# A macaron layer with linear attention: output projection as float32r passes over 512 columns, earlier norm pieces and key exp, another bank for pair 5, filled ends

**Profiler page.** One profiled execution on the slowest core, in us unless ns is written; L12 is line 12 of the kernel. 1 busy time (PEld: TensorE's weight loads), 2 busy tenths in 40 slices (PEclk: granted clock), 3 DMA queues, 4 the chain that ended last, 5 costly groups with the idle time before them and its releaser, 6 DMA issues.

```text
span 553.8 us, 19519 instructions
## 1 busy us (share of the span) xinstructions
PE 519.7 (94%) x8545; PEld 448.9 (81%) x8545; DVE 399.9 (72%) x1100; ACT 295.1 (53%) x577; POOL 74.3 (13%) x113
## 2 busy tenths in 40 slices
PE   3889799999999999999999999999999999999995
PEld 2677678977899788997889888898889987898894
DVE  5688776777687776778687776877768685667654
ACT  3556555556545565554754555545654547555341
POOL 4102002010220111201130101301112010101022
PEclk9999999999999999999999999999999999999999
DMA  6100000000000000000000000000000000000001
GB/s 199 33 3 22 2 2 3 21 2 3 1 22 2 2 21 1 23 2 22 1 2 21 4 21 1 11 12 3 21 2 2 3 11 13 1 2 4 21 1 39
DMA packets 12004, 8.13 MB, mean 15 GB/s; under 512 B 1552, under 2 KB 11408, under 8 KB 11920
## 3 DMA queue, kind: packets, MB, share of 16 engines
q1 hardware_dynamic: 7392, 4.79, 3.1%
q10 hardware_dynamic: 4528, 2.10, 1.4%
HBM read 4.79 MB, written 2.10 MB: 12 GB/s over the span
## 4 chain that ended last, share of the span: by engine, by line
PE 76%; DVE 13%; ACT 5%; issue 4%; POOL 1%; DMA 0%; SPq 0%; ACTq 0%; DVEq 0%; POOLq 0%
PE avs L605 10%; PE mx L396 9%; PE pr_q L438 7%; PE sc L571 7%; PE pr_k L438 6%; PE ks L529 5%; PE sc L438 4%; PE pr_k L536 4%; PE mx L421 4%; PE avs L588 4%; PE avs L438 4%; DVE probs L1019 3%; DVE kT L1003 2%; PE ks L553 2%; DVE state L1013 2%
## 5 line engine op out<-in xcount | busy, mean ns | idle before, releaser
L1019 DVE TENSOR_TENSOR probs<-sc,causal 128x512 f32<-128x512 f32 x128 | 82.1, 683 | 8.9 <-PE sc L571 8.8
L1003 DVE SCALAR_TENSOR_TENSOR kT<-e_k,r_k 128x512 f32<-128x512 f32 x64 | 44.1, 689 | 43.7 <-ACT r_k L833 43.7
L605 PE MATMUL avs<-v_aug,probs 128*64 128x65 f32 x2048 | 73.8, 225 | 0.0
L1003 DVE SCALAR_TENSOR_TENSOR qT<-e_q,r_q 128x512 f32<-128x512 f32 x64 | 44.0, 687 | 36.5 <-ACT r_q L840 36.2
L605 PEld LDWEIGHTS avs<-v_aug,probs 128*64 128x64 f32 x2048 | 64.9, 138 | 4.4
L839 ACT ACTIVATE e_q<-pr_q 128x512 f32<-128x512 f32 x64 | 38.4, 600 | 42.0 <-PE pr_q L438 42.0
L571 PE MATMUL sc<-qT,kT 64*64 64x128 f32 (+1 forms) x2048 | 59.3, 253 | 0.0
L396 PE MATMUL mx<-wo_sb,oT 128*128 128x128 f32 x448 | 59.2, 275 | 0.0
L857 ACT ACTIVATE state<-ks 128x65 f32<-128x65 f32 x64 | 14.5, 227 | 82.7 <-PE ks L553 82.6
L571 PEld LDWEIGHTS sc<-qT,kT 64*64 64x64 f32 x2048 | 48.7, 133 | 9.8 <-issue 6.3
L396 PEld LDWEIGHTS mx<-wo_sb,oT 128*128 128x128 f32 x448 | 55.0, 192 | 0.6
(11 more groups left out here) (193 smaller groups left out, 1037.8 us busy)
## 6 DMA issues: line engine op xcount, KB each, us to landing
x_in<-in_L_attn_x ACTq DMA_DIRECT2D x15, 64.0 KB, 2.3
x_in<-in_L_attn_x ACTq DMA_DIRECT2D x7, 128.0 KB
out<-x SPq DMA_DIRECT2D x7, 128.0 KB, 1.8
out<-x SPq DMA_DIRECT2D x14, 64.0 KB, 2.1
w_raw<-in_L_attn_Wv SPq DMA_DIRECT2D x1, 512.0 KB, 4.3
w_raw<-in_L_attn_Wk SPq DMA_DIRECT2D x1, 512.0 KB, 4.9
w_raw<-in_L_attn_Wq SPq DMA_DIRECT2D x1, 512.0 KB, 5.7
wo_sb<-in_L_attn_Wo SPq DMA_DIRECT2D x1, 512.0 KB, 7.0
```

The costliest lines, as they stand in the source:

```text
L605: last = pe.matmul(av_rows[r, e, c, 0:HEAD + 1], probs[:, p % 2, e, c, r], v_aug[:, c, p, e, 0:HEAD + 1], start=False, stop=(c == NC - 1), ...
L1003: dve.scalar_tensor_tensor(to[:, p % 3, :], e[:], 1.0, r[:], ALU.min, ALU.add).then_inc(phi_set, 1)
L1019: dve.tensor_tensor(probs[:, p % 2, e, :, :].rearrange("p (m n) t -> p m n t", n=2), sc[e][:].rearrange("p (m n t) -> p m n t", n=2, t=P), ...
```

**Old kernel.**

- time, median of 3 (lowest to highest): 554.85 us (554.37 to 555.12)
- profiled execution: time, span: 555.49 us, 553.8 us
- TensorE busy (share of the span): 519.7 us (94%)
- VectorE busy: 399.9 us (72%)
- ScalarE busy: 295.1 us (53%)
- GpSimd busy: 74.3 us (13%)
- chain that ended last: TensorE, VectorE, ScalarE, issue: 76%, 13%, 5%, 4%

**Computes.**

```python
x = x + 0.5 * layernorm(x) @ sign(weight).T
y = layernorm(x)                                   # no gain, no bias
h = layernorm(y) * ln1_g + ln1_b
Q, K, V = elu(h @ Wq) + 1, elu(h @ Wk) + 1, h @ Wv
S, z = cumsum over t of K_t V_t^T, cumsum over t of K_t
out = (Q_t S_t) / max(Q_t z_t, 1e-6)               # 16 heads of 64, side by side: 1024
y = y + out @ Wo                                   # Wo is 1024 x 128
y = y + gelu((layernorm(y) * ln2_g + ln2_b) @ Wf1) @ Wf2
x = x + y
x = x + 0.5 * layernorm(x) @ sign(weight).T
```

**Change tried.** The output projection keeps the weights stationary and makes three float32r passes over 512 tokens for each pair; its result comes out transposed, is copied by ScalarE (`yT`) and turned back by four transposes in a further use of `mx` ("wo_T"). For the passes ScalarE copies each output pair twice (`oT_hi`, and `oT`, now two buffers), and GpSimd subtracts the low part (`oT_lo`). Pair 5 is turned into the key bank `pr_k` and no longer into `ks`. On ScalarE the key exp goes ahead of the copy of the outputs. On VectorE the ln2 statistics move ahead of the query phi of step 5, and the ln2 normalisation and the MLP's statistics move too. The loads of x move from ScalarE's queue to SyncE's. Transposes of the identity into an unused bank stand in the head and before the last FFN. The turned chunks of a batch are 2 and 3 and no longer 1 and 3, with the orders of scores and mask to match; `x1_all` and `y0_all` keep four batches.

```diff
@@ GpSimd
+            def low_out(b, p):
+                pool.wait_ge(oT_set, b * NP + p + 1)
+                pool.tensor_tensor(oT_lo[:, p, :], oT[:, p % 2, :], oT_hi[:, p, :].bitcast(F32), ALU.subtract) \
+                    .then_inc(oT_lo_set, 1)
...
+                for p in range(NP):
+                    if p == 0 and late is not None:
+                        inverse_root("ffn2", late + 1)
+                    if p == ffn1_slot(turn) and a is not None:
+                        second_inverse_root(a + 2)
+                        inverse_root("in", a + 2)
+                    if p == 5 and c is not None:
+                        inverse_root("ln2", c + 1)
+                    if p >= 2:
+                        low_out(b, p - 2)
@@ TensorE
+        def turned_to(p):
+            return pr_k if p == NP - 3 else ks
...
-                for c in range(NC):
-                    last = pe.matmul(mx[:, c * P:(c + 1) * P], oT[:, p, c * P:(c + 1) * P], wo_sb[:, p, :],
-                                     start=(p == 0 and c == 0), stop=(p == NP - 1), skip_group_check=True)
+                pe.wait_ge(oT_lo_set, turn.back * NP + p + 1)
+                last = out_passes(mx, p)
...
+            def out_passes(to, p):
+
+                pe.matmul(to[:], wo_hi[:, p, :], oT_hi[:, p, :], start=(p == 0), stop=False)
+                pe.matmul(to[:], wo_lo[:, p, :], oT_hi[:, p, :], start=False, stop=False)
+                return pe.matmul(to[:], wo_hi[:, p, :], oT_lo[:, p, :], start=False, stop=(p == NP - 1))
+
+            def turn_y(turn):
+
+                mx_free(turn, "wo_T")
+                for c in range(NC):
+                    last = pe.transpose(mx[:, c * P:(c + 1) * P], yT[:, c * P:(c + 1) * P], ident[:])
+                last.then_inc(mx_filled, 1)
...
             def turn_out(b, p):
 
-                if p >= NP - 2:
+                if p == NP - 3:
+                    pe.wait_ge(k_rows_set, b * NP + NP)
+                elif p == NP - 2:
+                    pe.wait_ge(state_set, (b * NP + NP) * (NC - 2))
+                elif p == NP - 1:
                     pe.wait_ge(oT_set, b * NP + p)
-                if p < NP - 1:
-                    pe.wait_ge(state_set, (b * NP + min(p + 2, NP - 1) + 1) * (NC - 2))
+                else:
+                    pe.wait_ge(state_set, (b * NP + p + 3) * (NC - 2))
                 pe.wait_ge(out_rows_set, b * NP + (p + 1))
                 for c in range(NC):
-                    last = pe.transpose(ks[:, c * P:(c + 1) * P], o_rows[:, c, :], ident[:])
+                    last = pe.transpose(turned_to(p)[:, c * P:(c + 1) * P], o_rows[:, c, :], ident[:])
...
-                for c in range(NC):
-                    for h in ((0, 1), (1, 0))[c % 2]:
+                for c in (0, 2, 1, 3):
+                    for h in ((0, 1), (1, 0))[c // NH]:
...
-                elif 2 <= p <= 5 and turn.back is not None:
+                elif 2 <= p <= 4 and turn.back is not None:
                     out_projection(turn, 2 * p - 3)
+                elif p == 5 and turn.back is not None:
+                    turn_y(turn)
...
+            def slot_of_passes(turn, p):
+
+                if 1 <= p <= 4 and turn.back is not None:
+                    out_projection(turn, 2 * p - 2)
+                if p == 4 and turn.back is not None:
+                    out_projection(turn, 7)
...
-                elif 1 <= p <= 4 and turn.back is not None:
-                    out_projection(turn, 2 * p - 2)
...
-                    if p == 0 or p == NP - 1:
-                        slot_a(turn, p)
+                    if p == 0 and turn.late is not None:
+                        mlp_down(turn, range(NC - 1))
                     if p + 1 < NP:
                         turn_k(b, p + 1)
-                    if 0 < p < NP - 1:
-                        slot_a(turn, p)
+                    slot_a(turn, p)
                     if p + 1 < NP:
                         project_q(b, p + 1)
                     if p + 2 < NP:
                         project_k(b, p + 2)
-                    if p >= 2:
+                    slot_of_passes(turn, p)
+                    late_turn = p == NP - 1 and turn.late is None
+                    if p >= 2 and not late_turn:
                         turn_out(b, p - 2)
                     slot_b(turn, p)
 
                     scores(b, p)
+                    if late_turn:
+                        turn_out(b, p - 2)
...
+            def keep_busy(n):
+
+                for _ in range(n):
+                    pe.transpose(av[1][:, 0:P], ident[:], ident[:])
+
+            keep_busy(11)
             for g in range(2):
                 pe.wait_ge(rows_set["ffn1"], (g + 1) * NH)
                 turned_half((pr_k, pr_q)[g], rows["ffn1"], g).then_inc(head_rows_turned, 1)
+                keep_busy(1)
...
+            keep_busy(11)
             for g in range(2):
                 pe.wait_ge(rows_set["ln1"], (g + 1) * NH)
                 turned_half((mx, ks)[g], rows["ln1"], g).then_inc(head_xn_turned, 1)
+                keep_busy(3)
...
             sign_ffn(tail, "ffn2")
+            keep_busy(12)
@@ ScalarE
-                act.activation(oT[:, p, :], ks[:], ACT.Copy).then_inc(oT_set, 1)
+                act.activation(oT_hi[:, p, :], turned_to(p)[:], ACT.Copy)
+                if b * NP + p >= 2:
+                    act.wait_ge(oT_lo_set, b * NP + p - 1)
+                act.activation(oT[:, p % 2, :], turned_to(p)[:], ACT.Copy).then_inc(oT_set, 1)
...
                         exp_q(b, p + 1)
+                    if p + 2 < NP:
+                        exp_k(b, p + 2)
                     if p >= 2:
                         copy_out(b, p - 2)
-                    if p + 2 < NP:
-                        exp_k(b, p + 2)
...
+                    if p == 4 and turn.back is not None:
+                        copy_from_mx(turn, "wo", yT)
@@ VectorE
                     elif p == 5 and c is not None:
                         attention_residual(turn)
+                        ln2_statistics(turn)
...
                         phi(b, p + 1, "q")
-                    if p == 5 and c is not None:
-                        ln2_statistics(turn)
+                    if p == 6 and c is not None:
+                        if a is not None:
+                            dve.wait_ge(mx_filled, turn.mx("xn_T"))
+                        normalise("ln2", c + 1, y1, rows["ln2"])
                     if p + 2 < NP:
                         phi(b, p + 2, "k")
+                    if p == 0 and late is not None:
+                        mlp_residual_statistics(turn)
                     mask(b, p)
```

More of the change, by code:

```diff
@@ L32 @@
 LARGEST = float(np.finfo(np.float32).max)
-USES_OF_MX = ["mlp_T", "gelu0", "gelu1", "gelu2", "gelu3", "wf2", "ffn1_T", "ffn1", "wo", "ffn2_T", "xn_T", "ffn2"]
+USES_OF_MX = ["mlp_T", "gelu0", "gelu1", "gelu2", "gelu3", "wf2", "ffn1_T", "ffn1", "wo", "wo_T", "ffn2_T", "xn_T", "ffn2"]
 FRONT = ["ffn1_T", "ffn1", "xn_T"]
-BACK = ["wo"]
+BACK = ["wo", "wo_T"]
 class Turn:
@@ L73, in macaron_kernel @@
     NH = NC // 2
+    KEPT = 4
     HALF = [slice(g * NH * P, (g + 1) * NH * P) for g in range(2)]
@@ L88, in token_parts @@
             d, s = dram.rearrange("(c p) d -> p c d", p=P), sbuf
[L89 to L92, removed]
+            plain, turned = slice(first, min(last, NH)), slice(max(first, NH), last)
+            parts = []
+            if first < NH:
+                parts.append((d[:, plain, :], s[:, plain, :]))
+            if last > NH:
+                parts += [(d[0:HEAD, turned, :], s[HEAD:P, turned, :]), (d[HEAD:P, turned, :], s[0:HEAD, turned, :])]
+            return parts
         ident = sb("ident", [P, P])
@@ L101, in macaron_kernel @@
         w_lo = sb("w_lo", [P, 3, HD], F32R)
-        wo_sb = sb("wo_sb", [P, NP, D])
+        wo_raw = sb("wo_raw", [P, NP, D])
+        wo_hi = sb("wo_hi", [P, NP, D], F32R)
+        wo_lo = sb("wo_lo", [P, NP, D], F32R)
         wf1_hi = sb("wf1_hi", [P, F], F32R)
@@ L108, in macaron_kernel @@
         half_signT = sb("half_signT", [P, D])
-        x1_all = sb("x1_all", [P, B, T])
-        y0_all = sb("y0_all", [P, B, T])
+        x1_all = sb("x1_all", [P, KEPT, T])
+        y0_all = sb("y0_all", [P, KEPT, T])
         x_in = sb("x_in", [P, NC, D])
@@ L151, in macaron_kernel @@
         o_rows = sb("o_rows", [P, NC, P])
-        oT = sb("oT", [P, NP, T])
+        oT = sb("oT", [P, 2, T])
+        oT_hi = sb("oT_hi", [P, NP, T], F32R)
+        oT_lo = sb("oT_lo", [P, NP, T], F32R)
+        yT = sb("yT", [P, T])
         pr_k, pr_q = bank("pr_k"), bank("pr_q")
@@ L226, in macaron_kernel @@
         oT_set = sem("oT_set")
+        oT_lo_set = sem("oT_lo_set")
+        wo_hi_set, wo_lo_set = sem("wo_hi_set"), sem("wo_lo_set")
+        tail_oT_lo_set, tail_yT_set, tail_yT_turned = sem("tail_oT_lo_set"), sem("tail_yT_set"), sem("tail_yT_turned")
+        tail_oT_hi_set = sem("tail_oT_hi_set")
         x3_stored = sem("x3_stored")
+        def turned_to(p):
```

(149 more changed lines are left out.)

20 lines of the change are left out of this document (7 added, 13 removed).

**Effect.** Change in run time: -0.65%.

The changed kernel takes 551.57 us (median of 9 runs, 550.39 to 553.08) against 554.96 us for the kernel before on the same chip: 3.4 us less, a ratio of 0.9935 with a 95% interval from 0.9917 to 0.9953. Forecast were 543 us, in a range from 534 to 552. The profiled execution has a span of 549.6 us, 4.2 less than before.

A forecast was written before the change was run, and what follows sets the result against it. TensorE was taken to set the time in steady turns; 554.85 less 6 (projection), 6 (waits) and 2 (head), plus 3 (second copy), gave 543.9 us, rounded down to 543, range 534 to 552.

The forecast's parts named there:

- TensorE sets the time, so work taken off it counts: Steady turns: TensorE is busy 63.78 of 65 us, so work or waits taken off it count almost in full.
- The output projection as passes saves 0.9 us a turn, the turning of y included: Output projection: eight pairs cost 5.5 us as passes plus 0.36 for transposes, against 6.8; 6 us in seven turns.
- Moving the norm pieces and the key exp ahead frees about 6 us of waits: TensorE's 13.0 us of waits for state: moving ln2 statistics and key exp ahead should free about 6 us.
- The freed wait of step 5 counts almost in full: Steady turn: TensorE's wait for state, 0.94 us, where ln2 statistics delay the mask; freeing it counts almost in full.
- The subtraction on GpSimd fits into idle time: GpSimd: the new subtraction, 1.30 us judged by its residual sum, fits into that engine's idle time.
- The second ScalarE copy of a pair costs 3 us by holding the bank: ScalarE: the second copy, 0.60 us, keeps the ks bank longer; some 0.4 us in one step a turn, 3 us.
- The strongest other side of the forecast: Second copy holds up the next keys_values in five of eight pairs, all eight batches: 24 us back, about 565 us.
- Filling the head gives 2 us: Head: passes start every 0.43 us until 21.36 us, later every 0.23; filling should give 2 us.
- The tail is even: Tail: its output chain gets longer and its passes shorter, taken as even.

**Why the forecast had the direction and under a third of the size.**

The kernel became 3.4 us faster, 551.57 against 554.96 us; forecast were 12 us. The main cause of the shortfall is that two pieces of the norms were moved ahead of a mask on VectorE, where they delay what TensorE waits for next, and that one of them, the ln2 normalisation, there runs into GpSimd's new subtraction. With the ln2 normalisation of step 6 and the MLP's statistics of step 0 put back into their old places, and all else as changed, the kernel took 538.11 us, a ratio of 0.9684 (0.9662 to 0.9705). So these two moves cost some 13 us of a change that is worth 17.7 without them (538.11 against 555.78 us on the same chip). More than half of that is the meeting with GpSimd: with the subtraction held off until the mask was done, and nothing put back, the kernel took 544.31 us, 7.3 less; with the normalisation put back and nothing else, 542.39 us, only 1.9 less than that.

- *TensorE sets the time, so work taken off it counts.* It does where no new wait takes it up. In that kernel with both pieces back a turn took 63.22 us with TensorE busy for 62.52; before the change 65.20 with 63.98. In the changed kernel TensorE was busy for 63.00, one microsecond less, and the turn took 65.36.
- *The output projection as passes saves 0.9 us a turn, the turning of y included.* Right: TensorE's busy time fell by 0.98 us a turn, and the four steps that hold all but one pair of it became 1.00 us shorter, with passes 0.23 us apart and 0.35 us for the turning.
- *Moving the norm pieces and the key exp ahead frees about 6 us of waits.* This is the step that failed. It counted the one piece that left the stretch between query phi and mask, the ln2 statistics of step 5, and passed over the two that came into such a stretch. TensorE's wait for VectorE's state sums did fall, from 13.0 to 0.9 us. But the ln2 normalisation, put ahead of the mask of step 6, brought 9.4 us of waits for the divided output of pair 5, and with it alone put back the kernel took 542.39 us. The MLP's statistics, put ahead of the mask of step 0, held the residual that frees the shared bank, 0.52 us of wait for the first pass in each of five turns; with them alone put back it took 548.10 us. The diff showed both moves, and in the timeline before TensorE already waited 0.18 us for VectorE ahead of the turning of pair 5: there was no room for 1.1 us more in that chain. The forecast put this wait, too, down to the ln2 statistics, but the mask ahead of it had waited 0.91 us for TensorE's own scores. In place of the 6 us gained stand some 3 us lost, an estimate: the span fell by 4.2 us, with 2.15 gained in the head, seven turns at 1.0 for the projection, and 1.9 lost in the tail. The new bank for pair 5 and the new orders are in that remainder; no run took them out alone.
- *The freed wait of step 5 counts almost in full.* Not in the changed kernel: with the ln2 statistics put back behind the query phi it took 551.78 us. Step 5 got 0.79 us longer and step 6 0.71 us shorter. In this kernel one VectorE chain ends at pair 5, whatever TensorE does before, so to shorten TensorE's earlier wait only made the later one longer. Whether the move helps once the normalisation is out of the way was not tried.
- *The subtraction on GpSimd fits into idle time.* This failed too, and it is the largest single loss. It fits on GpSimd, but not beside VectorE. Where it ran at the same time as the normalisation, the four pieces took 2.07 us in place of 1.11. Held until the mask was done, and nothing else changed, it let them take 1.11 again, and the kernel took 544.31 us: 0.96 us in each of seven turns. The Trainium skill's page "SBUF — State Buffer", in its section on the two separate sides, calls the pair of ports that VectorE and GpSimd share an exclusive lock, held for a whole instruction, and not a split of bandwidth. The trace agrees: one piece took up to 1.31 us, as long as the subtraction, while the median of the 28 stayed at 0.34. That it is the ports, no run here shows by itself. The trace of the kernel before had such a meeting in its tail: of four equal pieces of a normalisation two took 0.60 us, and the two that ran beside GpSimd's residual sum (533.86 to 535.27 us) took 1.43:

```profile
532.70 0.60 DVE L992 TENSOR_SCALAR kT<-r_q,moments_ln,rstd_ln 128x128 f32<-128x128 f32 x2
533.91 1.43 DVE L992 TENSOR_SCALAR kT<-r_q,moments_ln,rstd_ln 128x128 f32<-128x128 f32 x2 [0.61 <-POOL rstd_ln L305]
```

- *The second ScalarE copy of a pair costs 3 us by holding the bank.* It did not: in the changed kernel no wait of TensorE's matmuls is put down to that bank's copies. The copies do harm elsewhere, when the key exp has to wait behind them on ScalarE: with the key exp put back there the kernel took 573.62 us, and TensorE's turning of the keys waited 18.1 us for VectorE's key phi in place of 4.3. The strongest other side of the forecast had feared 24 us from the copies, by holding up the key-value products. That 22 us came out is chance: no wait of those products' matmuls is listed in either kernel. The key exp's move, which the forecast counted only as a small help, is what averted the loss.
- *Filling the head gives 2 us.* Right in size: the first scores start at 27.99 us in place of 30.14. Before, the projection's passes started 0.43 us apart until 21.36 us and 0.23 apart later; in the changed kernel they are 0.23 apart from the first group on, from 16.46 us. No run left the filling out alone, so that it is the cause is not shown.
- *The tail is even.* Wrong by 2 us. At the last scores the changed kernel was 6.10 us ahead (511.86 against 517.96), at the end of the span 4.2. The timeline of its tail shows two new waits, for the low half of the last pair and for the ln2 rows behind the longer chain:

```profile
523.93 0.47 PE L443 MATMUL pr_k<-oT_hi,wo_hi 128*128 128x512 f32 x1 [0.99 <-DVE oT_lo L1295]
531.60 0.44 PE L732 MATMUL avs<-ident,kT 128*128 128x128 f32 x2 [1.50 <-DVE kT L1087]
```

The sum of the changed kernel's span, by the starts of scores in the two timelines: 2.15 us gained up to the first scores, 4.7 in the turns of batches 0 and 1, 0.9 lost in the five steady turns, 0.1 gained up to the last scores, and 1.9 lost in the tail: 4.2.

**What to carry to other kernels.**

A piece that is moved out of one stretch goes into another: for each move, look up what the engine does next there and who waits for its end, and subtract that slack before counting the gain. Waits of one engine that are fed by one chain of another are not a sum: here freeing the first did not pay, as the last one did not move. Before work is given to an idle engine, look at what its neighbours run at that time, and not only at its own idle share. When an engine gets more copies to do, look at what stands behind them in its queue, and not only at who needs the buffer.

**What the runs showed of the hardware.**

A GpSimd instruction of 128x512 with two inputs, 1.29 us on average, can stop a VectorE instruction that works from SBUF to SBUF until it ends: one 128x128 piece of the normalisation took 1.31 us in place of 0.34 beside the subtraction, and `u_lo` in the tail, started 0.24 us behind the start of GpSimd's residual sum, took 1.58 us in place of 0.69. VectorE's division, which reads PSUM, showed nothing of it: with the subtraction held until the mask was done, so that it ran from 247.08 to 248.35 us beside the division and the states, VectorE's timeline shows

```profile
247.35 0.69 DVE L1129 TENSOR_TENSOR o_rows<-avs,rden 128x512 f32<-128x512 f32 x1
247.95 0.47 DVE L1110 TENSOR_TENSOR state<-state,ks 128x65 f32<-128x65 f32 x2
```

with durations as before, 0.69 and 0.47 us.
